# A graph network's preparation stage: loads of x issued in front of the loads of edge attributes on one queue

### What does this kernel compute?

```python
h = relu(layernorm(x))                                    # nodes x 256
# first group: messages along edges, then a gated update
edge_in = concat([h[row], h[col], edge_attr])             # edges x 576
msg = relu(edge_in @ W1.T + b1) @ W2.T + b2
agg = segment_sum(msg, row)
x = x + gru(agg, h)
# second group: three layers of attention over the same edges,
# a layer norm after each, and a small network behind them
x = x + attention_layers(relu(layernorm(x)), edges, edge_types)
```

### Which lines change?

In the loop over turns 1 to 12, SyncE's program has the two loads of x for the turn in front of the four loads of attributes instead of behind them. The waits in front of each load, the loads themselves and all other engines' programs are the same.

```diff
             load_x_again(0)
             with sp.Fori(1, HALF) as m:
+                load_x_again(m)
                 load_attr(m)
-                load_x_again(m)
             for m in range(HALF, TURNS):
                 load_attr(m)
```

### Where does the old version spend its time?

One profiled execution on the slowest core, in us unless ns is written; L12 is line 12 of the kernel. 1 busy time (PEld: TensorE's weight loads), 2 busy tenths in 40 slices (PEclk: granted clock), 3 DMA queues, 4 the chain that ended last, 5 costly groups with the idle time before them and its releaser, 6 DMA issues.

```text
span 4893.3 us, 140096 instructions
## 1 busy us (share of the span) xinstructions
PE 3761.1 (77%) x36172; PEld 2922.4 (60%) x36173; DVE 3283.5 (67%) x9313; ACT 1240.5 (25%) x2644; POOL 2985.3 (61%) x3108
## 2 busy tenths in 40 slices
PE   5233323777777897788888888888888989998988
PEld 3111111555555444677777756777777567777776
DVE  9454443566666553488888845888888358888874
ACT  0011100444444212222222222222222222222223
POOL 3455556777777313677777714777776157777751
PEclk7566666788878898999999999999999999999999
DMA  9422222788884213566665034666651356666412
GB/s 373 106 77 76 75 77 69 136 147 140 141 142 87 56 61 103 160 166 177 169 170 149 11 102 137 169 177 167 169 132 27 94 142 172 175 171 170 112 32 68
DMA packets 625196, 621.89 MB, mean 127 GB/s; under 512 B 430254, under 2 KB 490078, under 8 KB 620352
## 3 DMA queue, kind: packets, MB, share of 16 engines
q0 software_dynamic: 196448, 443.25, 33.8%
q1 hardware_dynamic: 417408, 167.04, 14.6%
q10 hardware_dynamic: 11232, 10.23, 0.6%
HBM read 671.77 MB, written 123.01 MB: 162 GB/s over the span
## 4 chain that ended last, share of the span: by engine, by line
PE 49%; issue 15%; POOL 9%; DMA 9%; DVE 9%; ACT 7%; DVEq 1%; ACTq 1%; POOLq 0%; SPq 0%
PE bank L1774 15%; PE bank L1788 7%; ACT side L980 5%; POOL edge_records L699 5%; PE bank L1770 5%; DMA ring<-dst_rows,work 4%; PE bank L1756 4%; POOL ring L721 4%; PE bank L1693 3%; PE bank L1824 3%; DVE work L1337 3%; PE bank L1703 2%; DMA work<-in_x 1%; PE bank L1669 1%; DVE work L1077 1%
## 5 line engine op out<-in xcount | busy, mean ns | idle before, releaser
L784 POOL DMA_INDIRECT ring<-kv_rows,work x1776 | 1772.2, 998 | 589.4 <-issue 450.6
L1774 PE MATMUL bank<-big,side 128*128 x7104 | 1058.9, 282 | 0.0
L1774 PEld LDWEIGHTS bank<-big,side 128*128 128x128 f32 x7104 | 936.3, 192 | 49.8 <-issue 0.2
L721 POOL DMA_INDIRECT ring<-dst_rows,work x592 | 590.7, 998 | 190.0 <-issue 162.3
L1770 PE MATMUL bank<-neg,work 128*128 128x256 bf16 x1776 | 484.3, 273 | 219.7 <-ACT side L980 216.7
L1337 DVE TENSOR_REDUCE work<-bank 128x32 f32<-128x512 f32 x888 | 574.1, 682 | 52.4 <-PE bank L1774 51.0
L1390 DVE TENSOR_TENSOR work<-bank,work 128x1024 f32<-128x1024 f32 x444 | 543.6, 1224 | 15.4
L1756 PE MATMUL bank<-ident,ring 128*128 128x128 f32 x3552 | 510.6, 282 | 47.9 <-DMA ring<-kv_rows,work 34.4
L1361 DVE TENSOR_TENSOR work<-work,bank 128x64 f32 x1776 | 392.9, 221 | 230.2 <-DVE work L1361 102.5
L969 ACT ACTIVATE work<-work 128x64 f32<-128x64 f32 x444 | 113.9, 256 | 1673.0 <-DVE work L1348 1665.5
L1788 PE MATMUL bank<-work,ring 128*64 128x64 f32 x14208 | 513.6, 225 | 22.1 <-DVE work L1361 12.3
(11 more groups left out here) (244 smaller groups left out, 4621.5 us busy)
## 6 DMA issues: line engine op xcount, KB each, us to landing
edge_records<-ring POOLq DMA_DIRECT2D x37, 1024.0 KB, 41.5
work<-edge_records SPq DMA_DIRECT2D x148, 256.0 KB
ring<-kv_rows,work POOLq DMA_INDIRECT x1776
kv_rows<-side SPq DMA_DIRECT2D x75, 256.0 KB, 2.0
work<-edge_packs SPq DMA_DIRECT2D x444, 40.0 KB
hiddenT<-ring POOLq DMA_DIRECT2D x75, 128.0 KB, 2.0
ring<-dst_rows,work POOLq DMA_INDIRECT x592
big<-big SPq DMA_DIRECT2D x36, 256.0 KB, 3.2
```

Source lines behind the costliest of these rows:

```text
L721: pool.indirect_dma_start(qg[t], None, qrows, bass.IndirectOffsetOnAxis(ap=rec[g][:, k, R_DST:R_DST + 1].bitcast(I32), axis=0), bounds_che ...
L784: pool.indirect_dma_start(kv[t], None, kvrows, bass.IndirectOffsetOnAxis(ap=index[g][:, k:k + 1].bitcast(I32), axis=0), bounds_check=live_ ...
L1774: m = mm(banks[2 + z][:, cs + 8 * WIN * j:cs + 8 * WIN * (j + 1)], kT[k][:, P * j:P * (j + 1)], q, start=False, stop=j == 1)
```

### How long did it take before?

| | |
|---|---|
| time, median of 3 | 4887.58 us (4886.63 to 4889.41) |
| profiled execution | 4895.03 us, span 4893.3 us |
| busy over the span | PE 77%, DVE 67%, POOL 61%, ACT 25% |
| busy in 200 to 300 us | PE 36.77, DVE 44.99, ACT 11.46, POOL 51.59 us |
| granted TensorE clock in 200 to 300 us | 0.62 |
| DMA share in 200 to 300 us | 0.24 |

### What happened to the run time?

Faster: a run takes 3.1% less time than it did.

| | before | after |
|---|---|---|
| time, median of 4 | 4887.76 us (4886.63 to 4889.41) | 4732.99 us (4731.80 to 4737.45) |
| ratio | | 0.9685, 95% interval 0.9668 to 0.9702 |
| span of the profiled execution | 4893.3 us | 4732.0 us |
| start of the first matmul behind the stage's barrier (L1581) | 857.57 us | 702.93 us |
| 250 to 550 us: busy PE, DVE, POOL | 102.49, 138.41, 174.03 us | 151.05, 187.35, 229.12 us |

The kernel is 154.8 us faster, and in the profiled executions the first stage ends 857.57 − 702.93 = 154.6 us earlier: the gain comes from there. The spans of these two executions lie 161.3 us apart; the other 6.7 us come behind the stage and are no more than two executions of the kernel before differ by (4886.63 us, and 4895.03 us for the profiled one).

A forecast was written before the change was run, and what follows sets the result against it. GpSimd was to bound the first stage's turn: 36.3 us for 28 scatters, 38.5 us with small gaps. About 11 us less in each of twelve turns, some 135 us, gave 4,752 us, between 4,728 and 4,800 us.

The forecast's parts named there:

- The path before: First stage: once a turn, waits run from a scatter's end through the load of x to the next records; 49.6 us.
- The new floor: First stage after the change: GpSimd's 28 scatters set the turn at 36.3 us, 38.5 us with small gaps.
- VectorE's round: VectorE's part of a first-stage turn without its wait of 19.6 us: about 30 us, less than GpSimd's 36.3 us.
- The size: First stage: about 11 us less in each of twelve turns, some 135 us; stages behind a barrier unchanged.
- The range: Whole kernel: 4,728 us to 4,800 us (turns of about 42 us), around a forecast of 4,752 us.
- hardly a gap: Lower end of the forecast time, 4,728 us: GpSimd issues its scatters in the first stage almost without gaps.
- When x is issued: SyncE's loads of x go once ScalarE has read the buffers the turn before, about 36 us before the old load.
- The way to a slower kernel: Attributes behind x wait for ScalarE's second reading, past 5 us of slack; 1 us a turn gives 4,900 us; slower: 0.02.

### Why was the prediction right?

The main cause is a wait in program order. SyncE issues its loads one after another, each behind its own wait. The loads of x for a turn needed only two free buffers, but stood behind the fourth load of attributes, which waits until the same turn's second stream of scatters has landed. Node work on TensorE stands between the rank matmuls, so the ranks, the next records and the next scatters waited for that x. Once a turn, scatters, the load of x, the node work and the record ran one behind the other; in the turn read, GpSimd stood still for 11.50 us and VectorE for 19.64 us. With x in front, a turn fell from 50.3 to 37.3 us, twelve times, and the kernel from 4887.76 to 4732.99 us. That it is the wait's length was shown by moving x past fewer loads: in front of the fourth only, x went 8.2 us earlier, the turn was 8.4 us shorter and the kernel 99.7 us faster; past two loads it was 148 us faster, which can't be told from x in front of all four.

- *The path before.* The forecast read a loop through x once a turn from the chain of waits. Right: the loads of x are gone from the chain after, and with them left out altogether the kernel took 4737.84 us beside 4891.70 us for the kernel before, measured again, a ratio of 0.9682 where the change has 0.9685.
- *The new floor.* GpSimd was forecast to set the turn by its 28 scatters (36.3 us), with VectorE's round of 30 us below. Right: after the change GpSimd has about 0.3 us between scatters and, in 450 us of the stage, one wait of 7.3 us for a record, where it was 123.4 us before; and with one scatter in seven left out the stage's last scatter started 65.7 us earlier, where 71 us would be the whole of their issue.
- *The size.* The forecast took 49.6 us for the old turn and 38.5 us for the new, 11 us less in each of twelve turns, some 135 us; measured were 154.8 us. The new turn was 36.3 us for 28 scatters and 2.2 us for gaps, as records wait for a buffer and TensorE for ScalarE. Those gaps did not come. The count was short, though: 27.2 us, from the first start to the last of 21 scatters, was divided by 21, but between 21 starts lie 20 steps. The first and the last of them, in the kernel before:

```profile
450.86 0.97 POOL L699 DMA_INDIRECT edge_records<-ring,work  x1 [1.33 <-DVEq L1142]
...
478.06 0.97 POOL L699 DMA_INDIRECT edge_records<-ring,work  x1 [0.30 <-issue]
```

  With the last one's own 1.28 us (0.97 and the 0.30 us gap) 21 scatters take 28.5 us, and seven more at 1.28 us, with no gap beyond that one, make it 37.4 us for 28; the measured turn is 37.3 us. So the forecast's 38.5 us was 1.2 us too long, the difference of two errors. The old turn was read from one pair of loads; over eleven turns it is 50.3 us, 0.7 more. Together 1.9 us, and 13.0 × 12 = 156 us.
- *The range.* The time lay in it, near its lower end, and that is partly luck. The lower end, "hardly a gap" (4,728 us), was twelve times 49.6 − 36.3 = 13.3 us off the time before. With the scatters counted rightly it would have been twelve times 12.2 us, 4,741 us, and the measured 4732.99 us would have fallen below it: the miscount made up for the old turn that was read too short.
- *When x is issued.* The forecast said that x goes as soon as ScalarE has read the buffers. Not quite: in one turn after the change ScalarE ends that reading at 335.15 us, and x goes out at 342.26 us, right behind the fourth attribute load of the turn before (341.30 us). The same wait still stands in front of x, but a turn earlier. It costs nothing: ScalarE then waits 13.75 us for TensorE.
- *The way to a slower kernel.* Attributes held up by ScalarE's second reading, with 5 us of slack before. It did not come: the reading ends at 335.15 us and the next turn's first attributes go at 350.23 us, about 15 us later, when their buffer comes free.

### What carries over to other kernels?

On a queue whose loads each have a wait of their own, order the loads by when their waits end, not by the turn that they belong to: a load that is ready behind one that isn't takes on the other's wait, and if the other's wait depends on the first load's user, the turn closes into a loop. To size such a change, subtract the idle time that the loop causes on each engine from the turn; the engine with the longest remainder is the candidate for the new turn. Here that was GpSimd: its waits of 11.50 and 1.33 us, each without the 0.30 us that stays between any two scatters, leave 49.6 − 11.2 − 1.0 = 37.4 us, where VectorE has 49.6 − 19.6 = 30 us; 37.3 us came, so in this kernel no further allowance was due. Count steps and not starts, and take the turn from the first and the last of many, not from one.

### What did the runs show of the hardware?

GpSimd's scatter is longer when it starts while VectorE runs one of the four operations that build its one-hot matrices, by what is then left of that operation. After the change, one of VectorE's timeline and two of GpSimd's beside it:

```profile
352.90 6.43 DVE L1077 TENSOR_TENSOR work<-work 128x1456 bf16<-128x1456 bf16 x4 [0.57 <-DVE work L1139]
...
352.87 0.97 POOL L699 DMA_INDIRECT edge_records<-ring,work  x1 [0.30 <-issue]
354.15 1.27 POOL L699 DMA_INDIRECT edge_records<-ring,work  x1 [0.30 <-issue]
```

and in the kernel before:

```profile
406.81 6.43 DVE L1077 TENSOR_TENSOR work<-work 128x1456 bf16<-128x1456 bf16 x4 [0.57 <-DVE work L1139]
...
406.94 2.39 POOL L699 DMA_INDIRECT edge_records<-ring,work  x1 [0.30 <-issue]
```

VectorE's four operations take 1.67 us each (their mean in 250 to 550 us). The scatter at 352.87 starts just ahead of the first and keeps its 0.97 us. The one at 354.15 starts when 352.90 + 1.67 − 354.15 = 0.42 us of the first are left, and takes 0.30 us longer. The one at 406.94 finds 406.81 + 1.67 − 406.94 = 1.54 us left, and takes 1.42 us longer. In both cases that is the rest of VectorE's operation less 0.12 us, and so it is, to 0.12 or 0.13 us, for all 93 scatters that start during such an operation from 200 us on in the two kernels. The 20 that were under way when one started took 0.98 us at most. After the change it is some 1.2 us in a turn (four scatters of 1.27 or 1.28 us), now on the path.

The Trainium skill's page "SBUF — State Buffer", section "Who interferes with whom", says that a VectorE instruction with two inputs in SBUF contends with a GpSimd instruction that reads SBUF. It says too, of VectorE's two-port modes, that whoever issues first has the shared ports for the whole instruction and that the other is blocked fully. The trace agrees with that order for the operation here: the scatter that starts first loses nothing, and one that starts second loses the rest of the operation. No run left the one-hot operations out, so that the shared ports are the cause is not shown.

A scatter's bar on GpSimd is not its transfer: the bar that starts at 338.83 us after the change is 0.97 us long, and the data has landed 2.24 us after that start. The Trainium skill's page "Perfetto Trace Analysis", section "DMA Instruction — SWDGE (GPSIMD)", says that the bar ends when the descriptors have been generated and not when the data has been moved; the trace agrees with the second, 0.97 against 2.24 us, and shows no descriptors.
